# Re-slotting the PSUM banks of the MLP stage of a convolution and attention kernel

### What does this kernel compute?

```python
...
        x = shortcut + out
        h1 = jax.nn.gelu(_aff(x, alpha2, beta2, color2) @ fc1_w.T + fc1_b, approximate=False)
        x = x + (h1 @ fc2_w.T + fc2_b)
...
```

### Which lines change?

The eight banks are divided anew. Six form three slots of two banks, each of which holds half a row of first products; the halves of successive rows take them in turn. The other two belong to the second product, one row each in turn. TensorE now does the four fc1 matmuls of a row together, signalled once, and then fc2 of the row before; fc1 of a row waits until GELU has read the first half of the row before, fc2 until VectorE has read the result two rows back. ScalarE waits once for each row and takes the halves in the order 0, 1. The output tile has three buffers in place of two, and the loops' bodies hold three sets in place of one or two.

```diff
+MRING = 3
...
-        wide = ctx.enter_context(nc.psum_tensor("mlp_ps", [P, MROWS, PAIRS, W], F32))
+        wide = [ctx.enter_context(nc.psum_tensor(f"mlp_ps{i}", [P, 2, W], F32)) for i in range(MRING)]
+        narrow = [ctx.enter_context(nc.psum_tensor(f"mlp_out{i}", [P, W], F32)) for i in range(2)]
         fc2 = sb("fc2", [P, 2 * C])
         zt = [sb(f"z{s}", [P, MROWS, W]) for s in range(4)]
         hid = [sb(f"hid{s}", [P, PAIRS, W]) for s in range(2)]
-        yt = [sb(f"y{s}", [P, QC, QR, 2, R // QR // 2, QW]) for s in range(2)]
+        yt = [sb(f"y{s}", [P, QC, QR, 2, R // QR // 2, QW]) for s in range(MRING)]
         fc2_in = sem("fc2_in")
         z_in = [sem(f"z_in{s}") for s in range(4)]
-        y_out = [sem(f"y_out{s}") for s in range(2)]
+        y_out = [sem(f"y_out{s}") for s in range(MRING)]
         fc1_done, hid_ready, fc2_done, y_ready = sem("fc1_done"), sem("hid_ready"), sem("fc2_done"), sem("y_ready")
         block = ctx.enter_context(nc.Block())

-        def run(body, eng, last):
-
-            for u in range(4):
-                body(u, u % 4, 0, 0)
-            with eng.Fori(1, MSETS) as m:
-                for u in range(4):
-                    body(m * 4 + u, u, m, m)
-            for u in range(MUNITS, last + 1):
-                body(u, u % 4, MSETS - 1, u // 4)
+        def run(body, eng, per_set, drain=0):
+
+            n = MRING * per_set
+            for t in range(n):
+                body(t, t, 0)
+            rounds = MSETS // MRING
+            if rounds > 1:
+                with eng.Fori(1, rounds) as k:
+                    for j in range(n):
+                        body(k * n + j, j, k)
+            for t in range(rounds * n, MSETS * per_set + drain):
+                body(t, t % n, t // n)
...
+            def move(u, j, k):
+                if within(u, 4, MUNITS):
+                    sp.wait_ge(y_ready, MROWS * (u - 3))
+                sp.dma_start(zt[j % 4][:, :, :], z[bass.ds((k * MRING + j // 4) * SB, SB)].rearrange("b (c r) w -> (b c) r w", r=R)[
+                    :, j % 4 * MROWS:(j % 4 + 1) * MROWS, :]).then_inc(z_in[j % 4], 16)
+            run(move, sp, R // MROWS)
...
-            with pool.Fori(0, MSETS // 2) as k:
-                for s in range(2):
-                    store(k * 2 + s, s)
-            for s in range(2):
-                pool.wait_ge(y_out[s], STORES * MSETS // 2)
+                                       ).then_inc(y_out[j], 16)
+            run(store, pool, 1)
+            for s in range(MRING):
+                pool.wait_ge(y_out[s], STORES * len(range(s, MSETS, MRING)))
...
-            def fc2_row(n, r):
+            def fc1_row(n, j, k):
+                s, r = j // MROWS % 4, j % MROWS
+                if r == 0:
+                    pe.wait_ge(z_in[s], 16 * (k * MRING + j // R + 1))
+                if within(n, 1, MROW):
+                    pe.wait_ge(hid_ready, 2 * n - 1)
+                for p in range(PAIRS):
+                    rows = slice(p * 2 * C, (p + 1) * 2 * C)
+                    last = nc.tensor.matmul(wide[(2 * j + p // 2) % MRING][:, p % 2, :], w1[rows, p, :], zt[s][rows, r, :],
+                                            start=True, stop=True)
+                last.then_inc(fc1_done, 1)
+
+            def fc2_row(n, j):
                 pe.wait_ge(hid_ready, 2 * (n + 1))
+                if within(n, 2, MROW):
+                    pe.wait_ge(y_ready, n - 1)
                 for p in range(PAIRS):
-                    last = nc.tensor.matmul(wide[p * 2 * C:(p + 1) * 2 * C, r, 0, :], fc2[:, :], hid[r][:, p, :],
+                    last = nc.tensor.matmul(narrow[j % 2][p * 2 * C:(p + 1) * 2 * C, :], fc2[:, :], hid[j % 2][:, p, :],
                                             start=True, stop=True)
                 last.then_inc(fc2_done, 1)
 
-            def fc1_row(n, s, r, pairs):
-                for p in pairs:
-                    rows = slice(p * 2 * C, (p + 1) * 2 * C)
-                    last = nc.tensor.matmul(wide[:, r, p, :], w1[rows, p, :], zt[s][rows, r, :], start=True, stop=True)
-                last.then_inc(fc1_done, 1)
-
-            def unit(u, s, m, k):
-                for r in range(MROWS):
-                    n = u * MROWS + r
-                    if within(u, 1, MUNITS + 1):
-                        fc2_row(n - MROWS, r)
-                    if within(u, 0, MUNITS):
-                        if r == 0:
-                            pe.wait_ge(z_in[s], 16 * (k + 1))
-                        fc1_row(n, s, r, (2, 3, 1))
-                        if within(u, 1, MUNITS):
-                            pe.wait_ge(y_ready, n - MROWS + 1)
-                        fc1_row(n, s, r, (0,))
-            run(unit, pe, MUNITS)
+            def row(n, j, k):
+                if within(n, 0, MROW):
+                    fc1_row(n, j, k)
+                if within(n, 1, MROW + 1):
+                    fc2_row(n - 1, j - 1)
+            run(row, pe, R, 1)
 
         @block.scalar
         def _(act):
-            def unit(u, s, m, k):
-                if not within(u, 0, MUNITS):
-                    return
-                for r in range(MROWS):
-                    n = u * MROWS + r
-                    if within(u, 1, MUNITS):
-                        act.wait_ge(fc2_done, n - MROWS + 1)
-                    for half in (1, 0):
-                        act.wait_ge(fc1_done, 2 * n + (1 if half else 2))
-                        nc.scalar.activation(hid[r][:, 2 * half:2 * half + 2, :], wide[:, r, 2 * half:2 * half + 2, :], ACT.Gelu,
-                                             bias=b1[:, 0:1]).then_inc(hid_ready, 1)
-            run(unit, act, MUNITS - 1)
+            def row(n, j, k):
+                act.wait_ge(fc1_done, n + 1)
+                if within(n, 2, MROW):
+                    act.wait_ge(fc2_done, n - 1)
+                for half in range(2):
+                    nc.scalar.activation(hid[j % 2][:, 2 * half:2 * half + 2, :], wide[(2 * j + half) % MRING][:, :, :], ACT.Gelu,
+                                         bias=b1[:, 0:1]).then_inc(hid_ready, 1)
+            run(row, act, R)
 
         @block.vector
         def _(dve):
-            def row_pair(m, s, rp):
-                if rp == 0 and within(m, 2, MSETS):
-                    dve.wait_ge(y_out[s], STORES * (m // 2))
-                for r in range(MROWS):
-                    dve.wait_ge(fc2_done, R * m + MROWS * rp + r + 1)
-                    nc.vector.scalar_tensor_tensor(
-                        yt[s][:, :, r, rp % 2, rp // 2, :], wide[:, r, 0, :].rearrange("p (x c) -> p c x", c=QC), by[:, 0:1],
-                        zt[rp][:, r, :].rearrange("p (x c) -> p c x", c=QC), ALU.add, ALU.add).then_inc(y_ready, 1)
-
-            for s in range(2):
-                for rp in range(R // QR):
-                    row_pair(s, s, rp)
-            with dve.Fori(1, MSETS // 2) as k:
-                for s in range(2):
-                    for rp in range(R // QR):
-                        row_pair(k * 2 + s, s, rp)
+            def row(n, j, k):
+                s, rp = j // R, j % R // MROWS
+                if j % R == 0 and within(n, MRING * R, MROW):
+                    dve.wait_ge(y_out[s], STORES * k)
+                dve.wait_ge(fc2_done, n + 1)
+                nc.vector.scalar_tensor_tensor(
+                    yt[s][:, :, j % MROWS, rp % 2, rp // 2, :], narrow[j % 2][:, :].rearrange("p (x c) -> p c x", c=QC), by[:, 0:1],
+                    zt[rp][:, j % MROWS, :].rearrange("p (x c) -> p c x", c=QC), ALU.add, ALU.add).then_inc(y_ready, 1)
+            run(row, dve, R)
```

More of the change, by code:

```diff
@@ L840, in _ @@
             sp.dma_start(fc2[:, :], fc2_d).then_inc(fc2_in, 16)
-            def move(u, s, m, k):
-                if within(u, 0, MUNITS):
[L844 to L848, removed]
+            def move(u, j, k):
[4 more added lines that the diff above has]
+            run(move, sp, R // MROWS)
         @block.gpsimd
@@ L852, in _, with store @@
             by_parity = y.rearrange("(q c) e t x -> e c q t x", c=C)
-            def store(m, s):
+            def store(m, j, k):
                 first = IP // 2 * (m // (BPI // SB)) + 2 * SB * (m % (BPI // SB))
@@ L857, in store @@
                 for strip in range(SB):
-                    part = yt[s][strip * C:(strip + 1) * C, :, :, :, :, :]
+                    part = yt[j][strip * C:(strip + 1) * C, :, :, :, :, :]
                     even = by_parity[0][:, :, 2 * strip + 1:, :][:, :, bass.ds(first, 2), :]
                     odd = by_parity[1][:, :, 2 * strip:, :][:, :, bass.ds(first, 2), :]
-                    pool.dma_start(even, part[:, :, :, 1, :, :].rearrange("c q r t x -> c (q r) t x")).then_inc(y_out[s], 16)
+                    pool.dma_start(even, part[:, :, :, 1, :, :].rearrange("c q r t x -> c (q r) t x")).then_inc(y_out[j], 16)
                     for half in range(2):
@@ L864, in store @@
```

(10 more changed lines are left out.)

### What did one profiled run look like?

How to read it: one execution, slowest core, us unless ns; L and a number is a source line. 1 busy time by engine, 2 the same in 40 slices (tenths; PEclk the granted TensorE clock), 3 DMA queues, 4 the chain that set the end, 5 groups by cost and what they waited for, 6 DMA issues and landing times. The chain is left out here.

```text
span 9139.3 us, 325341 instructions
## 1 busy us (share of the span) xinstructions
PE 7775.2 (85%) x142834; PEld 4172.1 (46%) x142834; DVE 4241.4 (46%) x4219; ACT 4433.5 (49%) x4967; POOL 1536.0 (17%) x2469
## 2 busy tenths in 40 slices
PE   6995888887888888888888899989998999888886
PEld 2442666665666666666666422223333333323322
DVE  2444554554555554555555333335554555434433
ACT  3552444444444444444444566644443444355554
POOL 2333000000000000000000144420000000122222
PEclk9996999999999999999999999999999999999998
DMA  9994555544545544454455366654444445466665
GB/s 269 278 280 116 114 116 115 117 109 111 115 114 115 116 112 113 117 117 113 115 117 116 95 156 156 158 135 156 157 152 138 154 152 156 138 179 178 180 174 156
DMA packets 1090973, 1318.59 MB, mean 144 GB/s; under 512 B 155600, under 2 KB 890576, under 8 KB 1073520
## 3 DMA queue, kind: packets, MB, share of 16 engines
q1 hardware_dynamic: 917488, 881.88, 40.5%
q0 software_dynamic: 135552, 402.80, 13.9%
q10 hardware_dynamic: 36864, 16.79, 0.8%
HBM read 688.88 MB, written 557.06 MB: 136 GB/s over the span
## 5 line engine op out<-in xcount | busy, mean ns | idle before, releaser
L694 ACT ACTIVATE at_probs<-at_ps_t 128x1024 f32<-128x1024 f32 x1024 | 1048.3, 1024 | 1500.2 <-PE at_ps_t L590 1491.3
L756 DVE TENSOR_REDUCE at_top<-at_ps_s 128x16 bf16<-128x1024 f32 x1024 | 1258.8, 1229 | 1015.5 <-PE at_ps_s L575 964.8
L1023 PE MATMUL layer_ps<-layer_x_parts,layer_taps 128*128 128x512 f16 x4644 | 1177.2, 397 | 256.5 <-DVE layer_x_parts L1240 236.9
L1023 PE MATMUL layer_ps<-layer_h_parts,layer_taps 128*128 128x512 f16 x4644 | 1113.0, 380 | 12.9 <-DVE layer_y L1260 12.9
L1246 DVE TENSOR_TENSOR layer_h_parts<-layer_hidden,layer_h_parts 128x2048 f16<-128x2048 f32 (+1 forms) x195 | 443.8, 2276 | 951.7 <-ACT layer_h_parts L1211 951.7
L575 PE MATMUL at_ps_s<-at_ks,at_qs 96*64 96x128 f16 x16384 | 692.2, 229 | 203.6 <-DMA at_qs<-qk_scratch 114.5
L590 PE MATMUL at_ps_t<-at_qs,at_ks 98*64 98x128 f16 x16384 | 708.2, 230 | 182.7 <-issue 180.0
L1023 PEld LDWEIGHTS layer_ps<-layer_x_parts,layer_taps 128*128 128x128 f16 x4644 | 424.8, 99 | 959.6 <-issue 336.8
L1199 ACT ACTIVATE layer_hidden<-layer_ps,layer_bias 128x2048 f32<-128x2048 f32 (+1 forms) x195 | 384.0, 1969 | 967.0 <-PE layer_ps L1023 967.0
L622 PE MATMUL at_ps_sums<-at_probs,at_sum_marks 128*32 128x64 f32 x32768 | 647.7, 231 | 166.1 <-issue 164.5
L590 PEld LDWEIGHTS at_ps_t<-at_qs,at_ks 98*64 98x64 f16 x16384 | 522.3, 114 | 484.0 <-issue 416.0
(11 more groups left out here) (104 smaller groups left out, 9436.3 us busy)
## 6 DMA issues: line engine op xcount, KB each, us to landing
layer_x<-y SPq DMA_DIRECT2D x128, 1088.0 KB, 6.4
qk_scratch<-at_qk SPq DMA_DIRECT2D x256, 512.0 KB, 2.9
y<-layer_y POOLq DMA_DIRECT2D x248, 512.0 KB, 7.5
at_ks<-qk_scratch SPq DMA_DIRECT2D x1536, 64.0 KB
at_qs<-qk_scratch SPq DMA_DIRECT2D x768, 128.0 KB, 4.0
pos_x<-in_x SPq DMA_DIRECT2D x512, 128.0 KB, 7.6
y<-pos_y POOLq DMA_DIRECT2D x512, 128.0 KB, 6.8
at_x<-y SPq DMA_DIRECT2D x128, 512.0 KB, 5.5
```

The costliest lines, as they stand in the source:

```text
L694: nc.scalar.activation(probs[i % NPROBS][:, :, :], scores_t[:, :, :], ACT.Exp).then_inc(probs_ready, 1)
L756: nc.vector.tensor_reduce(top[half][:, :, 2 * (i % 4):2 * (i % 4) + 2].rearrange("q k j -> q j k"), scores[:, :, :].rearrange("q j (k m) - ...
L1023: last = nc.tensor.matmul(out[:, t, :], taps[:, wpart, t // 2, shift, :], src[:, bank_slots(t, shift), part, 2:2 + QW], start=(shift == 0 ...
```

### What were the times without the change?

| what | value |
|---|---|
| median of the runs | 9164.3 us |
| time of the profiled execution | 9141.04 us |
| its span on the engines | 9139.3 us |
| first start of an MLP matmul, last start of its VectorE operation | 5170.6 us, 6031.8 us |
| TensorE busy over the whole span | 7775.2 us (85%) |
| ScalarE busy over the whole span | 4433.5 us (49%) |
| VectorE busy over the whole span | 4241.4 us (46%) |
| one GELU of half a row (128x1024 f32), count 512 | 1113 ns |
| one VectorE operation of a row (128x512 f32), count 256 | 1123 ns |

### Did it help?

Run time went down by 2.5%.

The kernel after takes 8916.4 us (median of 4 runs, 8907.5 to 8937.5), against 9162.3 us before (the three runs told above and a fourth of 9110.7 us). The medians differ by 245.9 us; the ratio over all runs is 0.9745 with a 95% interval of 0.9716 to 0.9774, a gain of 2.6%. The forecast was 8933 us, with a range of 8895 to 8990.

What follows compares the result with a forecast made beforehand. It took a loop of waits through TensorE and VectorE, 3.36 us a row, to pace the MLP stage; 2.43 us after saves 0.93 us on 256 rows: 9164 - 239 + 8 for traffic = 8933 us, between 8895 and 8990.

Steps and rivals of the forecast that it cites:

- The loop that remains: MLP stage after the change: ScalarE with fc1 sets the pace, 1.11 us GELU, 0.07 hand-over, 1.25 fc1, 2.43 us a row.
- the four matmuls: fc1 on TensorE: four matmuls overlap and take an estimated 1.25 us until the next GELU; three take 1.19 us.
- The feared way to slower: fc1's fourth matmul does not overlap and adds 1.12 us: row 3.49 us, kernel 9198 us; chance of slower 0.03.
- The allowance for traffic: MLP stage: 8 us given back for late loads and stores, as the DMA share rises from 0.62 to about 0.86.
- and the lone matmul: MLP stage: the change takes VectorE and pair 0's lone fc1 matmul off the 3.36 us loop that sets the pace.

### Why was the prediction right, and where it was off?

**The main cause.** The change gains 245 us because the second product now has PSUM banks of its own. Before, it wrote into bank 0 of its row's own four, which the GELU of half 0 had emptied. In the order of TensorE's program the lone fc1 matmul (pair 0, two rows on) that needs this bank next stands ahead of the next fc2. It waited until VectorE had read the bank, and the next fc2, which writes into the other bank 0, waited behind it. So VectorE's 1.12 us stood between one fc2 and the next: fc2 to VectorE 1.13 us, VectorE 1.12, hand-over 0.06, the lone fc1 matmul 1.05, together the 3.36 us of a steady row. The last two steps in the trace of before, where VectorE's operation ran from 5401.55 for 1.12 us:

```profile
5402.73 1.12 PE L886 MATMUL mlp_ps<-mlp_z,w 32*128 32x512 f32 x2 [0.18 <-DVE mlp_y L925]
...
5403.78 1.06 PE L879 MATMUL mlp_ps<-mlp_hid,mlp_fc 128*32 128x512 f32 x8
```

After, a row takes 2.38 us. That VectorE was on the loop before and is off it after is shown by doubling its work: the kernel before went from 3.36 to 4.40 us a row (at the full TensorE clock), the kernel after stayed at 2.38 with VectorE busy 94% of the time. What is not shown is that banks of its own are the only way to get fc2 and VectorE off the loop: the old banks with the lone matmul moved behind the next fc2 were not tried.

**The loop that remains was named rightly, and nearly sized.** The prediction summed a GELU of half a row, a hand-over and four fc1 matmuls, 1.11 + 0.07 + 1.25 = 2.43 us. Measured are 1.11, 0.06 and 1.21, together 2.38. The term that was too large is the four matmuls: three took 1.19 us from their start to the GELU, and the fourth adds 0.02. The Trainium skill (TensorEngine Tiling (Array Packing), Key Properties) says that different tiles can execute matmuls in parallel; the trace agrees, with four fc1 matmuls up to the next fc2 in 1.07 us and one alone in 1.05 us. Without rounding the row is 2.375 us, 0.055 below the sum, and over 256 rows that is 14 us of the gain.

**The feared way to slower did not happen.** It was that the fourth matmul would not overlap with the other three and add 1.12 us.

**The allowance for traffic was not needed.** The prediction gave back 8 us for late loads and stores, since the DMA share would rise from 0.62 to about 0.86. It rose to 0.82 over the stage and 0.85 in its steady part, the z loads landed after 5.4 us in place of 3.8 (medians), and no row waited for one after the first.

**What the prediction lacked is small, and luck made up for it.** 256 rows at 3.365 and 2.375 us (unrounded) differ by 253 us, the stages by 245. The prediction multiplied rows and had no term for the 8 us between; by chance the 8 us that it allowed for traffic make up for them, so that its net gain of 231 us is short of the measured 245 by the 14 us of the row alone. The 8 us are in the stage's fill, its drain and the rows outside the loop: in the execution that was traced the first two rows ran at a TensorE clock of 0.50 and took 3.32 and 3.89 us (2.5 us together over two steady rows), and rows at the start and the end that open a new z tile (the input of two rows) take 2.46 us.

**One part of the change works against it.** The prediction said that the change takes VectorE "and the lone matmul" off the loop, as if both were needed. The second brings nothing by itself. With the four fc1 matmuls put together and the banks left as before, rows took 3.38 and 3.47 us and the kernel was 0.33% slower than before: TensorE then idles 1.25 to 1.34 us a row until VectorE is done. With the new banks and fc1 in two halves, each with a wait and a signal of its own, the stage took 571.9 us, 45 less than after the change, and the kernel, on another chip and against the kernel before on the same chip, 0.9701 of its time in place of 0.9745. The intervals of these two ratios just touch, so the rows show it better: 2.20 us in place of 2.38. The second half's matmuls run beside the first half's, so the division costs 0.04 to 0.23 us and no turn (1.18 or 1.37 us in place of 1.14), while ScalarE's idle time falls from 0.26 us a row to 0.17 us in two rows. The expectation that two halves would cost two turns, 3.1 us a row, was wrong: what made the lone matmul of the kernel before cost 1.05 us was the wait for VectorE ahead of it. The third output buffer and the longer loops alone changed nothing (862.4 against 862.3 us for the stage).

**What limits the stage now.** ScalarE works 2.12 us of each 2.38, and waits the rest for fc1. The Trainium skill (TensorEngine Tiling (Array Packing), PSUM Bottleneck) says that once tiling has made TensorE faster, emptying PSUM may become the limit; the trace agrees in part: ScalarE, which empties fc1's banks, is busy 89% of the steady stretch and 96% in the kernel with fc1 in two halves, but TensorE is busy 90% and 100% there, so it is the loop of the two and neither of them alone.

### What carries over to other kernels?

Where a result is written into a bank that an earlier step has just emptied, its reader joins the loop that frees the bank, and everything behind the next write to that bank in the writing engine's order waits too: add up the start-to-start times around that loop, and if they give the pace, move the result to a bank of its own before anything else is tuned. An engine that is idle for two thirds of the time can be on that loop (VectorE was busy 1.12 of 3.36 us); doubling its work tells whether it is. A matmul that is cheap beside its neighbours cost its whole length (1.05 us) where an unmet wait stood ahead of it; where the wait was met in time, a group in two halves cost 0.04 us more than one. Grouping to save a turn that lies beside the loop brought nothing.

### What did the hardware show that was not expected?

TensorE's granted clock moved with a change on another engine. With VectorE's work doubled in the kernel before, TensorE ran at 1.00 (2.4 GHz) for a row or two, idling 1.22 us in a row for VectorE, and then at 0.50 (1.2 GHz) for three to five rows, in which it idled only 0.24 to 0.26 us each; then the clock came back, and so on through the stage. Rows took 4.40 us at the one level and 6.2 us at the other, and the kernel lost 550 us in place of the expected 270. The Trainium skill (TensorE: Matmul & The Clock Gate, What's actually happening) describes the same two levels, 1.2 and 2.4 GHz; the trace agrees on the levels. But the kernel with four matmuls together and the old banks idled 1.25 to 1.34 us in each row and kept 1.00 over the stage, so idle time alone does not tell when the clock falls:

```profile
5129.00:6008.00 879.00, 548.97 (x4096) 124.44 (x4096) 286.35 (x256) 542.51 (x512) 388.23 (x744) 1.00 0.61 149
```

The two are single executions on different chips; in the stages behind the MLP both show a clock of 0.96. Why they differ stays open.
